# Six stage buffers, three places for split slabs, and every sum of two weight slabs on GpSimd

**Trace summary.** The page is one execution under the profiler, slowest core; times in us unless marked ns, Lnnn a source line. Parts: engine busy times, 40 slices in busy tenths (PEclk is TensorE's granted clock), DMA queues, the critical chain, the costliest instruction groups (busy, mean ns, idle before and its releaser), DMA issues.

```text
span 2468.3 us, 27142 instructions
## 1 busy us (share of the span) xinstructions
PE 2349.8 (95%) x10208; PEld 1930.5 (78%) x10208; DVE 1632.2 (66%) x2120; ACT 1032.0 (42%) x1433; POOL 80.5 (3%) x35
## 2 busy tenths in 40 slices
PE   5996987799899999999999999999999999999999
PEld 4785775577688888888888888888888888888887
DVE  6944655578969446566977645656896935556685
ACT  3432322244355433235455442335446433324444
POOL 2200000022300000000000000000000000000000
PEclk9998998899999999999999999999999999999999
DMA  5556556666632322333232322233232322323221
GB/s 188 193 161 192 178 179 190 194 231 203 229 105 94 102 94 97 100 120 103 94 103 87 105 100 94 93 131 102 90 100 96 100 99 93 100 94 102 94 94 35
DMA packets 82660, 305.90 MB, mean 124 GB/s; under 512 B 9306, under 2 KB 9306, under 8 KB 81506
## 3 DMA queue, kind: packets, MB, share of 16 engines
q1 hardware_dynamic: 82530, 304.17, 37.8%
HBM read 267.42 MB, written 36.72 MB: 123 GB/s over the span
## 4 chain that ended last, share of the span: by engine, by line
PE 75%; DMA 11%; DVE 9%; issue 2%; POOL 1%; SPq 1%; ACT 0%; DVEq 0%; POOLq 0%; ACTq 0%
PE bank L715 25%; PE bank L716 25%; PE bank L717 25%; DMA stage<-w_slabs 10%; DVE w L427 3%; DVE t_lo L449 1%; DVE stage L254 1%; DMA kept<-stage 1%; DVE joined L438 1%; POOL stage L254 1%; SPq L282 1%; ACT w L331 0%; DVE odd L465 0%; DVE odd L497 0%; DMA odd<-x 0%
## 5 line engine op out<-in xcount | busy, mean ns | idle before, releaser
L715 PE MATMUL bank<-t_hi,w 128*128 128x512 f32 x3392 | 1333.7, 393 | 100.6 <-DVE t_lo L449 49.0
L716 PE MATMUL bank<-t_lo,w 128*128 128x512 f32 x3392 | 1329.0, 392 | 0.0
L717 PE MATMUL bank<-t_hi,w 128*128 128x512 f32 x3392 | 1328.2, 392 | 0.0
L715 PEld LDWEIGHTS bank<-t_hi,w 128*128 128x128 f32 x3392 | 642.4, 189 | 249.3 <-issue 66.5
L427 DVE TENSOR_TENSOR w<-stage,w 128x1024 fp32r<-128x1024 f32 x424 | 524.4, 1237 | 442.9 <-ACT w L331 442.8
L717 PEld LDWEIGHTS bank<-t_hi,w 128*128 128x128 f32 x3392 | 642.4, 189 | 134.9
L716 PEld LDWEIGHTS bank<-t_lo,w 128*128 128x128 f32 x3392 | 643.0, 190 | 133.1
L331 ACT ACTIVATE w<-stage 128x1024 fp32r<-128x1024 f32 x424 | 444.0, 1048 | 280.8 <-DVE stage L254 167.1
L345 ACT ACTIVATE t_hi<-joined 128x512 fp32r<-128x512 f32 x360 | 227.0, 632 | 794.7 <-PE bank L717 520.6
L449 DVE TENSOR_TENSOR t_lo<-joined,t_hi 128x512 fp32r<-128x512 f32 x360 | 263.7, 733 | 14.9 <-ACT t_hi L345 14.9
L345 ACT ACTIVATE t_hi<-odd 128x512 fp32r<-128x512 f32 x128 | 80.6, 630 | 241.1 <-PE bank L717 241.1
(11 more groups left out here) (43 smaller groups left out, 667.4 us busy)
## 6 DMA issues: line engine op xcount, KB each, us to landing
stage<-w_slabs SPq DMA_DIRECT2D x284, 512.0 KB, 3.7
stage<-kept SPq DMA_DIRECT2D x210, 512.0 KB, 3.2
kept<-stage SPq DMA_DIRECT2D x70, 512.0 KB, 6.1
odd<-x SPq DMA_DIRECT2D x8, 1024.0 KB, 7.8
out<-odd SPq DMA_DIRECT2D x8, 2.0 KB
cols<-columns SPq DMA_DIRECT2D x1, 28.0 KB, 1.7
bias_out<-out_bias SPq DMA_DIRECT2D x1, 0.0 KB
```

Source lines behind the costliest of these rows:

```text
L715: nc.tensor.matmul(to, wh, hi, start=k == 0 and not on, stop=False, skip_group_check=on)
L716: nc.tensor.matmul(to, wh, lo, start=False, stop=False, skip_group_check=on)
L717: done = nc.tensor.matmul(to, wl, hi, start=False, stop=end, skip_group_check=on)
```

**Old kernel.**

- median of 3 runs: 2470.88 us (2468.71 to 2471.63)
- profiled execution: 2470.12 us, span 2468.3 us
- TensorE (PE) busy: 2349.8 us, 95%
- VectorE (DVE) busy: 1632.2 us, 66%
- ScalarE (ACT) busy: 1032.0 us, 42%
- GpSimd (POOL) busy: 80.5 us, 3%
- HBM read, written: 267.42 MB, 36.72 MB
- granted TensorE clock, mean: 0.985

**Reference program.**

```python
xw = x @ cross_w
h = x * xw[:, None] + cross_b + x          # 4096 x 512
h = jax.nn.relu(h @ W1.T + b1)             # 512 -> 2048
h = jax.nn.relu(h @ W2.T + b2)             # 2048 -> 2048
h = jax.nn.relu(h @ W3.T + b3)             # 2048 -> 1024
h = jax.nn.relu(h @ W4.T + b4)             # 1024 -> 512
return h @ Wo.T + bo
```

**Change tried.** RAWS goes from 4 to 6, SLABS from 4 to 3, AHEAD from 3 to 2. All sums are made by GpSimd, so VectorE's program no longer has `join_slab`. The store of a sum is issued two slabs behind its load, not one. The work ahead of the loop is reordered for the shorter lead.

```diff
-RAWS = 4
-SLABS = 4
+RAWS = 6
+SLABS = 3
-AHEAD = 3
+AHEAD = 2
...
-            by = "dve" if la is L2 else "pool"
+            by = "pool"
... (sync)
-                if g >= 1 and g - 1 in save_no:
-                    save(g - 1)
+                if g >= 2 and g - 2 in save_no:
+                    save(g - 2)
... (scalar, ahead of the loop)
-            split_slab(2)
... (vector, ahead of the loop)
-            split_slab(0)
             multiply_feature(0, 0, 0)
...
             join_tile(0)
+            split_slab(0)
+            split_tile(0)
             multiply_feature(0, 0, 2)
             multiply_feature(0, 0, 3)
-            split_tile(0)
...
             join_tile(1)
-            split_slab(1)
             split_tile(1)
... (vector, the loop over tiles)
-                if k % la.steps == 0:
-                    g = slab_of(n) + AHEAD
-                    if g in join_no and join_no[g][0] == "dve":
-                        join_slab(dve, nc.vector, g)
-                    if g - 1 in split_no:
-                        split_slab(g - 1)
+                g = slab_of(n) + AHEAD
+                if k % la.steps == 0 and g - 1 in split_no:
+                    split_slab(g - 1)
```

More of the change, by code:

```diff
@@ L120, in build @@
     from_kept, save_no, raw_no, split_no, join_no = {}, {}, {}, {}, {}
-    saves, raws, splits, pairs = [0] * RAWS, 0, 0, {"dve": 0, "pool": 0}
+    saves, raws, splits, pairs = [0] * RAWS, 0, 0, {"pool": 0}
     for g, (b, la, i, s) in enumerate(order_of_slabs):
@@ L189, in build @@
         ones_set = sem("ones_set")
-        w_joined = {"dve": sem("w_joined_by_dve"), "pool": sem("w_joined_by_pool")}
+        w_joined = {"pool": sem("w_joined_by_pool")}
         w_hi_done, w_split = sem("w_hi_done"), sem("w_split")
```

**Forecast.** It took loads to set the pace in block 0 and TensorE to bind blocks 1 to 3. One term, 40 second-layer pairs gaining 1.1 us each, some 44 us, gave 2426 us, between 2398 and 2450.

**After the run.** Faster: a run takes 2.6% less time than it did.

The kernel took 2405.31 us (2400.96 to 2411.19, four runs) against 2471.26 us (2468.71 to 2473.59): a ratio of 0.9735, 95% interval 0.9712 to 0.9758, or 66 us less. The forecast of 2426 us had the direction right and the range holds the time; the gain is half as large again as the 44 us of the sum.

A forecast was written before the change was run, and what follows sets the result against it.

The forecast's parts named there:

- the 44 us of the sum: Block 0, layer 2: 40 pairs gain 1.1 us each, some 44 us, all on the path that sets the end.
- the old loop: Layer 2's waits before the change: pair's load, VectorE's sum, split of the slab before, next load's issue; 8.2 us with gaps.
- another one: Loop left in layer 2: load g+1 waits for slab g-2's store, landing 6.1 us after issue; about 7.1 us.
- would only shift: Blocks 1 to 3 are bound by TensorE, so block 0's gain of some 44 us passes to the end.
- the way it gave to a slower kernel: Blocks 1 to 3: later splits behind bank drains; 1 us stall at each of 69 product ends gives about 2496 us.
- layer 3 would hardly move: Layer 3 already sums on GpSimd, and its period, bound by the same store, hardly moves.
- the old period, 8.2 us: Layer 2 before the change: one loop of waits per slab takes 8.2 us, against TensorE's 5.44 us per slab.
- layer 1, where GpSimd made the sums already, hardly moves: Layer 1's period is bound by the same store as layer 2's new loop, so it hardly changes.
- added nothing for the lead: The lead in all stays five slabs, three pairs staged and two split, for two and three; no term added.
- the sum leaving VectorE: Layer 2: the change takes the 1.22 us sum off VectorE, where the split of 1.15 us waited behind it.
- GpSimd's longer sum: Layer 2: GpSimd's sum takes 2.67 us against 1.22, but with three pairs it is no longer in the loop.
- the new floor: Layer 2's period after the change: about 7.1 us through the store, still above TensorE's 5.44 us.

**Why the forecast had the direction right and the gain too small.**

**The main cause.** In block 0 the loads of weight pairs wait for their places, and TensorE waits for the loads. Before, a pair's loads waited for the split of the slab two back, and VectorE did that split only behind the next sum; sums came 8.4 us apart. The change breaks that loop twice: six buffers let a load reach three pairs back, and GpSimd takes the sum off VectorE. Each break by itself is enough. The move of the sums alone took 2425.2 us, and layer 2 fell from 389.1 to 340.2 us; six buffers with the shorter lead and the later store, sums left on VectorE, took 2407.6 us, and layer 2 fell to 344.1; all together took 2405.3 and 337.9. So the buffers without the move give 64 of the 66 us, the move without the buffers 47. The shorter lead without the added buffers gave nothing (2475.1 against 2472.1 us).

**What the forecast got right.** It said that behind the old loop stands another one: the load of slab g+1 waits for the store of slab g-2, which is issued just behind load g, and that this gives 7.1 us per pair. Steady turns measured 7.0 to 7.15 us. SyncE's waits for stores in layer 2 were as long before (229.6 us) as after (215.8); what went are the waits for the split that came behind them, from 53 to 15. It said that blocks 1 to 3, bound by TensorE, would only shift: block 1 went from 578.8 to 579.3 us, so splitting weights one slab later behind the bank drains, the way it gave to a slower kernel, cost nothing to speak of. It said that layer 3 would hardly move, being bound by the same store: 176.3 to 175.8 us, and with the store issued one slab earlier 161.3.

**Layer 2, a term of about the right size.** It took 1.1 us off each of 40 sums, 44 us, and 51.2 were measured. It had read the old period, 8.2 us, from one undisturbed turn; over the longer stretch of sums the mean was 8.40 us, as some loads took 7 us and not 5.4. The new period is 7.15 us over the last 18 sums, which would give 50 us for 40, but 7.57 over all 24 of that stretch, which would give 33. From the first to the last sum of its stretch, the two stretches together got 29 us shorter (319.7 to 290.6 us); the other 22 us of layer 2 lie around them, where the forecast had no term and no run tells the parts from each other. That 44 came so near to 51.2 is in part luck.

**Layer 1, a term left out.** This step failed: it said that layer 1, where GpSimd made the sums already, hardly moves, and it added nothing for the lead because three pairs staged and two slabs split are as many slabs as two and three. Layer 1 went from 82.0 to 66.4 us, nearly TensorE's own 65.8. The runs show three steps. With four buffers, the old lead and the sums moved alone it took 81.6 us; with the short lead and the new order of the start, still four buffers, 75.9; with six buffers as well and the store one slab behind, 74.6 (sums of layer 2 on VectorE) and 71.8 (on GpSimd); with the store two slabs behind, 67.1 and 66.4. So the shorter lead or the new order, which weren't separated, is worth 6 us, the buffers by themselves 1 to 4, and the late store, which costs layers 2 and 3 so much, gives layer 1 another 5.4 and 7.5. Why it does was not tried: with the store one slab behind, SyncE waited 14.8 us in layer 1 for sums that it was to store, with the store two behind 0.7, but a wait of SyncE need not be one of TensorE. Each figure is from one trace. With the 2 us lost at the start, 13.6 of the 66 us come from layer 1.

**What it credited wrongly.** It began with the sum leaving VectorE, and said that GpSimd's longer sum (2.4 us in most turns of layer 2, against 1.22) is out of the loop thanks to three pairs. It is out of it with two pairs as well (340.2 us), and with six buffers the move is worth some 2 us at most: with the store late 2407.6 against 2405.3 us, with the store early 2366.9 against 2364.8, with ranges that overlap.

**What it accepted as given.** It counted the 7.1 us as the new floor, which is right of this kernel, but the store two slabs behind is itself a part of the change, and it is what costs most. With the store issued one slab behind its load and all else as in the change, the kernel took 2364.8 us, 40.5 less: the store is then issued a load earlier and lands in 4.0 us, not 6.2, SyncE waits 1.6 us for stores in layer 2, and layer 2 takes 304.6 us, 1346 matmuls without a gap. The Trainium skill says in DMA: Bandwidth & Descriptors, Anatomy of one DMA — SWDGE (gpsimd) path, that a wait on a semaphore is made by the issuing sequencer before dispatch, not by the DMA engines. The traces agree for the loads that SyncE issues here: the waits show at SyncE, and with the store late and the sums on VectorE a load was issued at 205.01 us, just behind the store's landing at 204.95.

**What to carry to other kernels.**

Where one queue issues loads and stores in program order, write down for every load what it waits for, in its place in that order, and follow each wait to the issue that it hangs on; the longest such loop divided by the slabs in it is the period. An added buffer takes a store's landing out of the loop only if that store is issued a full turn ahead of the load that needs its place, so with every added buffer look again at where the stores stand. A long total of waits is not yet the loop: ask which wait ends last. Take a period from many turns, and ask of each stage apart what a deeper buffer and a moved store give it: here the late store helped layer 1 and held layers 2 and 3.

**What the runs showed of the hardware.**

GpSimd's sum of two slabs and VectorE's operations on two tensors hold each other up. In layer 3 of the kernel after, VectorE's operations and then GpSimd's (start, us, what; two sums in one row):

```profile
552.61 2.67 DVE L437 TENSOR_TENSOR joined<-even 128x512 f32<-128x512 f32 x1
555.20 2.88 DVE L448 TENSOR_TENSOR t_lo<-joined,t_hi 128x512 fp32r<-128x512 f32 x1
558.21 0.69 DVE L437 TENSOR_TENSOR joined<-even 128x512 f32<-128x512 f32 x1
```

```profile
546.47 11.06 POOL L254 TENSOR_TENSOR stage<-stage 128x1024 f32<-128x1024 f32 x2 [4.04 <-DMA stage<-w_slabs]
```

A sum on VectorE that takes 0.69 us alone took 2.67 beside a sum on GpSimd, and two sums on GpSimd took 11.06 us beside a busy VectorE, where one alone takes 2.39. The Trainium skill, GPSIMD Engine Reference, section Specifications, says that GpSimd's SBUF interfaces are shared with VectorE, with contention where VectorE's instructions have two SBUF inputs, among others; the trace agrees. So sums that leave VectorE need not relieve it. With six buffers and the store one slab behind, VectorE was busy for 210.4 us in layer 2 when it made the 40 sums itself, and for 229.1 us when GpSimd made them: taking 49 us of sums away left it 19 us busier. (With the store two behind it fell by 32 us, from 209.0 to 176.9.) It cost no time there, as layer 2 took 304.6 us either way. In layer 3 of the kernel after, where VectorE is busy for 157 of 176 us, the chain of waits goes through such stretched operations; what they cost the kernel in all was not tried by itself.
